# Moving VectorE's epilogue steps within a block and giving half of the low-part subtractions to GpSimd in a masked attention kernel

## What was changed

The subtraction for groups with an even number moves to GpSimd, and the one for odd groups stays on VectorE; each engine counts on a semaphore of its own, and TensorE and the refill wait on the one of their group. On VectorE `base` moves from step 11 of a block to step 12 and `add_part` of the block's first chunk from step 13 to step 12; `moments` moves from step 15 to step 16; on GpSimd `inverse_std` moves from step 16 to step 17 (steps counted from the block's first score step). `norm_shift` stays at step 17.

```diff
@@ -549,7 +549,8 @@
     scores_ready, pv_done = sem("scores_ready"), sem("pv_done")
     slot_filled, masked, shifted = sem("slot_filled"), sem("masked"), sem("shifted")
     top_steps, top_turned, max_found, max_spread = sem("top_steps"), sem("top_turned"), sem("max_found"), sem("max_spread")
-    exp_done, hi_ready, lo_ready = sem("exp_done"), sem("hi_ready"), sem("lo_ready")
+    exp_done, hi_ready = sem("exp_done"), sem("hi_ready")
+    lo_ready = [sem("lo_even"), sem("lo_odd")]
     part_taken, part_added, base_made = sem("part_taken"), sem("part_added"), sem("base_made")
     tops_full, negmax_made, part_w_ready, g_part_made = sem("tops_full"), sem("negmax_made"), sem("part_w_ready"), sem("g_part_made")
     rden_made, merged, y_ready, stat_steps = sem("rden_made"), sem("merged"), sem("y_ready"), sem("stat_steps")
@@ -645,7 +646,7 @@
             def weigh(p, half):
                 c, i = divmod(p, CG)
                 if half == 0:
-                    pe.wait_ge(lo_ready, p + 1)
+                    pe.wait_ge(lo_ready[p % 2], p // 2 + 1)
                     if i == 0 and c > 0:
                         pe.wait_ge(part_taken, QT * c)
                 for k in range(GK // 2 * half, GK // 2 * (half + 1)):
@@ -722,7 +723,7 @@
                 dve.wait_ge(hi_ready, g + 1)
                 if g > 1:
                     dve.wait_ge(pv_done, g - 1)
-                nc.vector.tensor_tensor(p_lo[:, g % 2], ring[:, g % GB], p_hi[:, g % 2], ALU.subtract).then_inc(lo_ready, 1)
+                nc.vector.tensor_tensor(p_lo[:, 1], ring[:, g % GB], p_hi[:, 1], ALU.subtract).then_inc(lo_ready[1], 1)
 
             def row_max(e):
                 at = tops[:, e % 2]
@@ -792,18 +793,17 @@
                     shift_scores(t - 3)
                 if i in (1, 2) and CG <= t < NG + CG:
                     shift_scores(t - 3)
-                if LAG_EXP <= t < NG + LAG_EXP:
+                if LAG_EXP <= t < NG + LAG_EXP and t % 2 == 1:
                     low_parts(t - LAG_EXP)
                 if (e := first_of(t, GB)) is not None:
                     row_max(e)
-                if (e := first_of(t, GB + 3)) is not None:
+                if (e := first_of(t, GB + 4)) is not None:
                     base(e)
-                if (e := first_of(t, GB + 5)) is not None:
                     add_part(2 * e)
                 if (e := first_of(t, GB + 6)) is not None:
                     add_part(2 * e + 1)
                     merge(e)
-                if (e := first_of(t, GB + 7)) is not None:
+                if (e := first_of(t, GB + 8)) is not None:
                     moments(e)
                 if (e := first_of(t, GB + 9)) is not None:
                     norm_shift(e)
@@ -878,9 +878,15 @@
                 pool.wait_ge(q_hi_done, b + 1)
                 nc.gpsimd.tensor_tensor(q_in[:, b % 2, 1], q_raw[:], q_in[:, b % 2, 0], ALU.subtract).then_inc(q_split, 1)
 
+            def low_parts(g):
+                pool.wait_ge(hi_ready, g + 1)
+                if g > 1:
+                    pool.wait_ge(pv_done, g - 1)
+                nc.gpsimd.tensor_tensor(p_lo[:, 0], ring[:, g % GB], p_hi[:, 0], ALU.subtract).then_inc(lo_ready[0], 1)
+
             def refill(g):
                 if g + GB < NG:
-                    pool.wait_ge(lo_ready, g + 1)
+                    pool.wait_ge(lo_ready[g % 2], g // 2 + 1)
                     fill(g % GB)
 
             def inverse_std(e):
@@ -895,8 +901,10 @@
                 fill(slot)
             for t in range(STEPS + 6):
                 if LAG_EXP <= t < NG + LAG_EXP:
+                    if t % 2 == 0:
+                        low_parts(t - LAG_EXP)
                     refill(t - LAG_EXP)
-                if (e := first_of(t, GB + 8)) is not None:
+                if (e := first_of(t, GB + 9)) is not None:
                     inverse_std(e)
                 if t % GB == 5 and t // GB + 1 < NB:
                     queries_low(t // GB + 1)
```

## The program it belongs to

```python
scale = 1.0 / 16
lQ, lK, lV = masked_x @ Wlq, x @ Wlk, x @ Wlv + blv
gQ, gK, gV = masked_x @ Wgq, x_bar @ Wgk, x_bar @ Wgv + bgv   # x_bar: the mean row of x
es, eV     = masked_x @ Wes, masked_x @ Wev + bev
local  = where(adj, lQ @ lK.T * scale, -1e9)                  # 4096 x 4096
glob   = gQ @ gK.T * scale
m      = maximum(max(local, axis=1), maximum(glob, es))
le, ge, ee = exp(local - m), exp(glob - m), exp(es - m)
denom  = sum(le, axis=1) + ge + ee
res    = le / denom @ lV + ge / denom * gV + ee / denom * eV
return layernorm(x + maximum(res, masked_x))
```

## The kernel as it stood

| | before |
|---|---|
| device time, median of 3 | 896.6 us |
| the profiled execution's own time | 898.7 us |
| its span in the trace | 897.0 us |
| TensorE busy (matmul) | 840.7 us, 94% |
| VectorE busy | 760.4 us, 85% |
| ScalarE busy | 372.7 us, 42% |
| GpSimd busy | 178.1 us, 20% |
| VectorE `p_lo` subtraction, 128x1024 | x128, mean 1224 ns |
| VectorE busy in 400 to 447 us | 42.21 us of 47.00 |
| TensorE matmul busy in 400 to 447 us | 45.02 us of 47.00 |
| mean granted TensorE clock, whole span | 0.99 |

### Profiler output for the unedited kernel

The page is one execution under the profiler, slowest core; times in us unless marked ns, Lnnn a source line. Parts: engine busy times, 40 slices in busy tenths (PEclk is TensorE's granted clock), DMA queues, the critical chain, the costliest instruction groups (busy, mean ns, idle before and its releaser), DMA issues. The chain is left out here.

```text
span 897.0 us, 16466 instructions
## 1 busy us (share of the span) xinstructions
PE 840.7 (94%) x6790; PEld 825.8 (92%) x6790; DVE 760.4 (85%) x902; ACT 372.7 (42%) x508; POOL 178.1 (20%) x200
## 2 busy tenths in 40 slices
PE   7999999999999999999999999999999999999975
PEld 6898989899999999998999999999989999999975
DVE  5853798998989899899989898998989898989983
ACT  5543234244534434353435344343534353443443
POOL 5400221121121221211221221211112212212000
PEclk9999999999999999999999999999999999999988
DMA  8278111111011212121110112121211101110101
GB/s 286 83 251 268 48 49 48 48 47 61 25 48 36 72 36 72 36 60 48 55 52 25 48 44 65 37 71 36 60 48 55 53 25 48 48 60 24 59 13 36
DMA packets 40585, 57.92 MB, mean 65 GB/s; under 512 B 3520, under 2 KB 22080, under 8 KB 40512
## 3 DMA queue, kind: packets, MB, share of 16 engines
q1 hardware_dynamic: 40240, 56.64, 20.2%
q10 hardware_dynamic: 272, 0.26, 0.1%
HBM read 44.24 MB, written 12.65 MB: 63 GB/s over the span
## 5 line engine op out<-in xcount | busy, mean ns | idle before, releaser
L626 PE MATMUL s_ps<-q_in,k_hi 128*128 128x256 f32 x2048 | 373.4, 282 | 1.3 <-PEq L109 1.3
L658 PE MATMUL o_ps<-v_hi,p_hi 128*128 128x258 f32 x1024 | 297.6, 291 | 22.0 <-ACT part L848 21.3
L626 PEld LDWEIGHTS s_ps<-q_in,k_hi 128*128 128x128 f32 x2048 | 315.5, 188 | 1.4 <-issue 1.4
L660 PE MATMUL o_ps<-v_hi,p_lo 128*128 128x258 f32 x1024 | 290.5, 284 | 0.0
L659 PE MATMUL o_ps<-v_lo,p_hi 128*128 128x256 f32 x1024 | 289.6, 283 | 0.0
L626 PE MATMUL s_ps<-q_in,k_lo 128*128 128x256 f32 x1024 | 288.4, 282 | 0.0
L875 POOL MEMSET ring<- 128x1024 f32 x128 | 121.7, 954 | 651.2 <-DVE p_lo L725 596.0
L825 ACT ACTIVATE p_hi<-ring 128x1024 fp32r<-128x1024 f32 x128 | 135.8, 1061 | 232.4 <-PE o_ps L660 231.2
L821 ACT ACTIVATE ring<-ring 128x1024 f32<-128x1024 f32 x128 | 134.7, 1052 | 202.3 <-DVE ring L719 202.3
L658 PEld LDWEIGHTS o_ps<-v_hi,p_hi 128*128 128x128 f32 x1024 | 195.5, 191 | 25.0 <-issue 24.1
L725 DVE TENSOR_TENSOR p_lo<-ring,p_hi 128x1024 fp32r<-128x1024 f32 x128 | 156.6, 1224 | 69.9 <-ACT p_hi L825 68.7
(11 more groups left out here) (102 smaller groups left out, 579.7 us busy)
## 6 DMA issues: line engine op xcount, KB each, us to landing
mask_in<-in_mask SPq DMA_DIRECT2D x64, 256.0 KB, 2.8
self_values<-e_out SPq DMA_DIRECT2D x16, 260.0 KB, 2.8
e_in<-self_values SPq DMA_DIRECT2D x16, 260.0 KB, 2.7
stage<-in_xT SPq DMA_DIRECT2D x8, 512.0 KB, 6.9
stage<-in_mxT SPq DMA_DIRECT2D x8, 512.0 KB, 4.3
queries<-q_out SPq DMA_DIRECT2D x16, 256.0 KB, 3.5
q_raw<-queries SPq DMA_DIRECT2D x16, 256.0 KB, 3.1
mx_in<-in_mx SPq DMA_DIRECT2D x16, 256.0 KB, 3.6
```

Source lines behind the costliest of these rows:

```text
L626: last = nc.tensor.matmul(s_ps[:, j % 2, QB * k:QB * (k + 1)], a[:, c, at], q_in[:, b % 2, h, c], start=(n == 0), stop=(n == len(steps) - 1))
L658: nc.tensor.matmul(o[:, 0:VW], p_hi[:, p % 2, at], v_hi[:, tile], start=first, stop=False)
L660: last = nc.tensor.matmul(o[:, 0:VW], p_lo[:, p % 2, at], v_hi[:, tile], start=False, stop=final)
```

## Expected

The prediction took TensorE to bound the attention stage: 896.6 - 21.3 - 11.0 = 864.3 us, with about 1 us lost at the end and 2 to 3 us added for small waits, gave 868 us, 8 times in 10 between 862 and 882.

## Timing with the edit

Change in run time: -4.0%.

The changed kernel takes 861.2 us, the median of four runs (860.9 to 861.9), against 896.6 us: a ratio of 0.960, 95% interval 0.959 to 0.962. It is 35.4 us faster. The profiled execution took 861.9 us with a span of 860.2 us; before, they were 898.7 and 897.0 us.

A forecast was written before the change was run, and what follows sets the result against it.

The forecast's parts named there:

- the two waits: TensorE's idle time in each attention block, 21.3 and 11.0 us in all; both should go, leaving 864.3 us.
- VectorE's load: VectorE, busy 44 of 49.2 us a block before, comes to about 44 to 46 of 47, which just fits.
- TensorE sets the pace: In the attention stage TensorE is busy 45.0 of 47 us; its idle time is two waits a block.
- the first wait: TensorE waits for ScalarE to empty the sum's banks, 21.3 us in all; the addition a step earlier should remove it.
- the second wait: TensorE waits for the maxima's reduction behind VectorE's batch statistics, 11.0 us; statistics placed behind the reduction should remove it.
- The give-back: A few small waits left because VectorE's load just fits its block; 2 to 3 us added to the time.
- The loss by GpSimd's interference: VectorE work beside GpSimd's subtractions, 10.3 us of them a block, slows down; estimated to cost VectorE 3 to 5 us.
- GpSimd's subtraction, put at 2.6 us: One subtraction on GpSimd takes about 2.6 us, twice its half-size one's 1.28 us.
- The stage after the last score: At the end, where no scores are left, GpSimd's room before its weighted sum is gone; about 1 us lost.
- The path to a slower kernel: VectorE stands still for all GpSimd subtractions: 51.2 us a block, about 930 us; slower by over 0.2% given 0.09.

## Afterwards

### Why the prediction was right in kind and its range too high

The main cause of the 35.4 us is that TensorE, which sets the pace, no longer waits inside a block: its recorded waits for ScalarE's part (21.3 us) and for the reduced maxima (11.0 us) fell to 2.6 and 0.5 us, and a block went from 49.22 us with 2.00 idle to 46.82 us with none. Three parts of the change were needed together. With VectorE's steps moved alone the kernel took 900.9 us, with the subtractions shared alone 883.3 us, with all but the move of `base` and the first addition 879.4 us, with all but the move of the statistics and the inverse deviation 884.4 us.

The mechanism of the prediction held. What failed are two terms of its sum, which both erred to the same side: it took the two waits at 32.3 us from their recorded idle time, where they cost about 35 us, and it charged 2 to 3 us for small waits that VectorE's load would leave, where there were none. A wait in the first block that it did not name also fell away.

- That TensorE sets the pace, that the first chunk's addition frees the buffer too late, and that moving it a step earlier lifts the first wait: right. With `base` and the addition back at their old steps the wait was 21.4 us again, against 2.6 us.
- That the second wait goes because the statistics now stand behind the reduction: right, but not the only way, and not the whole reason. The moves alone brought this wait down to 0.5 us; the shared subtractions alone, with every step where it was, brought it down to 2.1 us. The prediction did not see that the wait comes back in another way once the first one is gone: GpSimd's subtraction then falls on VectorE's merge and stretches it from 0.88 to 2.71 us. With the statistics at the old step and the rest of the change made, the wait was 18.0 us; with the one subtraction beside the merge cut to 8 columns it was 2.1 us and the kernel took 861.7 us. So the move pays for a cost that the change itself brings, and it was partly luck that the prediction had it in its sum for another reason.
- The worth of the two waits, taken as 21.3 + 11.0 = 32.3 us from the record: too small, and this is the first term that failed. A matmul here is recorded 0.28 us long while the next one starts 0.12 us after it; idle time is counted from the recorded end, so that each gap hides 0.16 us, and after a gap the next start is up to 0.2 us away. One such gap, before the change, counted as 1.24 us of waiting:

```profile
604.07 0.27 PE L626 MATMUL s_ps<-q_in,k_lo 128*128 128x256 f32 x1
605.59 0.35 PE L658 MATMUL o_ps<-v_hi,p_hi 128*128 128x258 f32 x1 [1.24 <-ACT part L848]
605.78 0.28 PE L659 MATMUL o_ps<-v_lo,p_hi 128*128 128x256 f32 x1
```

  The two starts are 1.52 us apart instead of 0.12, which is 1.40 us lost. A block lost 49.22 - 46.82 = 2.40 us, where 2.00 were recorded as idle. Fourteen blocks had both waits and one more the first alone, together about 35 us. On the other side, 3.1 us of the 32.3 us stayed, at the first block and after the last score, so that 29.2 us of recorded waiting were worth about 35 us.
- The first block, which the sum did not have: a wait of 2.2 us for the folded maxima went and one of 0.8 us for GpSimd's subtraction came. The stage from the first to the last score matmul went from 769.4 to 731.3 us, 38.1 us less. That is 3 us more than the two waits; the net of these two is about half of it, and the rest is not assigned.
- The give-back, put at 2 to 3 us for small waits that would be left: there was none, and this is the second term that failed. VectorE's load was judged well. Its busy time in a block is 42.2 us, and with the 2.2 us that it stands still before `norm_shift`, waiting for GpSimd's inverse deviation, it comes to 44.4 us, inside the 44 to 46 us foreseen. But with 44.4 us of 46.8 us TensorE did not wait for it once between the first block and the last score, and with the standing still taken away (32.2 us down to 1.8 us) the kernel took 861.9 us, no less. The loss by GpSimd's interference, put at 3 to 5 us a block, was 42.2 - (44.2 - 4.9) = 2.9 us.
- GpSimd's subtraction, put at 2.6 us, took 2.65 us on average. The stage after the last score, put 1 us longer, took 40.1 instead of 39.7 us.
- The path to a slower kernel, VectorE standing still for all 10.3 us of GpSimd's subtractions in a block: it did not come. VectorE lost 2.9 us a block, not 10.3, since not every instruction of it is held, and those that are only where they meet one.

In the profiled executions the parts add up: 897.0 - 38.1 for the stage of the scores + 0.9 for its later start + 0.4 behind it = 860.2 us, the span measured. Both terms and the first block pulled the same way, and the measured 861.2 us lies 0.8 us below the range.

### What to carry to other kernels

Price a wait of a pipelined engine by the distance between the starts on either side of it, less the usual distance, and not by its recorded idle time; over 29 short waits the difference here was about 6 us. Do not charge for the idle time of an engine that does not set the pace; look for the step at which it is too late for the one that does. And when work is moved to GpSimd, look at which VectorE instruction it will run beside once the other waits are gone, since the instructions shift against each other with them.

### What the runs showed of the hardware

In these rows, VectorE instructions with two inputs in SBUF that meet a GpSimd subtraction seem to wait for its end. A running maximum of 128x1024, 1.23 us otherwise, in the kernel that makes all of the change but the move of the statistics and the inverse deviation:

```profile
519.70 1.35 DVE L686 COPY_PREDICATED ring<-mask_in,s_ps 128x1024 f32<-128x1024 uint8 x1 [1.12 <-PE s_ps L627]
521.09 1.84 DVE L694 TENSOR_TENSOR top<-ring 128x1024 f32<-128x1024 f32 x1
...
544.46 1.59 DVE L694 TENSOR_TENSOR top<-ring 128x1024 f32<-128x1024 f32 x1
```

GpSimd's subtractions beside them, same kernel:

```profile
519.44 2.41 POOL L885 TENSOR_TENSOR p_lo<-ring,p_hi 128x1024 fp32r<-128x1024 f32 x1 [5.56 <-ACT p_hi L825]
...
542.24 2.73 POOL L885 TENSOR_TENSOR p_lo<-ring,p_hi 128x1024 fp32r<-128x1024 f32 x1 [4.83 <-ACT p_hi L825]
```

Both maxima end 1.08 us after GpSimd's subtraction (522.93 against 521.85, 546.05 against 544.97), though they lie 0.76 and 0.51 us beside it, which fits a full stop better than a shared rate. The masking at 519.70 us, which reads one of its inputs from PSUM, lies wholly beside the first subtraction and takes 1.35 us; one of before, at 586.74 us with no subtraction of GpSimd beside it, took 1.34 us. The Trainium skill, page "SBUF — State Buffer", section "SBUF: two separate sides", says that GpSimd and a VectorE instruction with two SBUF inputs lock a shared pair of ports for a whole instruction, and that the loser blocks fully; these rows agree, and so does the merge of 2.71 us instead of 0.88 us, which ends 0.68 us after GpSimd's subtraction. The second subtraction, 2.73 instead of 2.41 us, started while VectorE's addition, also with two SBUF inputs, was under way, which fits the same rule the other way round.

The stage after the last score took 40.1 us at a mean granted clock of 0.84 in the changed kernel, and 37.0 us at 0.88 with `base` and the first addition back at their old steps. How much of the 3.1 us is the clock's is not shown, since VectorE was also busy for 19.6 instead of 21.2 us there; why the clock differs was not tried.
